# Row sends spread over the steps, a late transpose, and the attention state updated on VectorE

### What is the reference?

```python
h = _layernorm(x) * (1 + ca) + sa
q, k = softmax(q), softmax(k)                    # per head
k = (1.0 - smear) * k + smear * k_prev
attn = tril(einsum('bhid,bhjd->bhij', q, k) * mask)   # 8 heads decay by distance, 8 have no decay
o = einsum('bhij,bhjd->bhid', attn / (attn.sum(-1) + eps), v)
x = x + ga * _ln(silu(p) * o @ W_out)
h = _layernorm(x) * (1 + cb) + sb
logits = h @ Wg.T;  top 2 of 8 experts
x = x + gb * sum(top_w * (gelu(h @ W1[e].T + b1[e]) @ W2[e].T + b2[e]))
```

### What was edited?

Three things. A chunk's eight sends are issued two in each step, one ahead of the gate and one behind the keys (in the last chunk three, three and two as before, the first of each ahead of the gate). TensorE transposes the normalised tile behind the output projection and not ahead of the gate's transposes, and ScalarE takes it up behind the copy of the projection. And TensorE forms only the chunk's own products; VectorE masks them into a buffer of their own and, one step later, multiplies the batch's state by its decay and adds them, in two instructions of eight heads each. The state is then kept in four buffers, one for each batch, and updated in place.

```diff
-        state = sb("state", [P, B + 1, H, 32])
+        state = sb("state", [P, B, H, 32])
+        own_kv = sb("own_kv", [P, H, VW])
...
 # ScalarE, step
                     act.copy(gT[:, :, :], TA[:, 0:2 * P]).then_inc(s["gt"], 1)
-                    if z_there(n):
-                        act.activation(zT_all[:, (n + 6) * P:(n + 7) * P], TA[:, 384:512], ACT.Identity,
-                                       bias=1.0).then_inc(s["n_za"], 1)
...
                     until(act, s["y"], n)
+                    if z_there(n):
+                        until(act, s["n_zT"], n - 1)
                     act.copy(y_all[:, (n - 1) % 4, :], TA[:, 256:256 + D]).then_inc(s["yc"], 1)
+                    if z_there(n):
+                        act.activation(zT_all[:, (n + 6) * P:(n + 7) * P], TA[:, 384:512], ACT.Identity,
+                                       bias=1.0).then_inc(s["n_za"], 1)
...
 # GpSimd
-            SENDS = {0: (0, 1, 2), 1: (3, 4, 5), 2: (6, 7)}
-
-            def sends(c, b):
+            def sends(c, b, early):
                 if c > 0 and routed(c - 1):
-                    for i in SENDS.get(b, ()):
-                        send(c - 1 - BEHIND, i)
-                if c == NC - 1 and b == 3:
+                    if c < NC - 1:
+                        send(c - 1 - BEHIND, 2 * b + (not early))
+                    elif b < 3:
+                        for i in (3 * b,) if early else range(3 * b + 1, min(3 * b + 3, 2 * B)):
+                            send(c - 1 - BEHIND, i)
+                if c == NC - 1 and b == 3 and not early:
                     for i in range(6):
                         send(KNOWN - 1, i)
...
+                sends(c, b, True)
                 if n > 0:
                     gate(n - 1, (b - 1) % B)
...
-                sends(c, b)
                 if n + 2 < NT:
                     keys(n + 2)
+                sends(c, b, False)
...
 # VectorE
+            def carry(n, b):
+                until(dve, s["s1"], n + 1)
+                until(dve, s["o"], n + 1)
+                for half_ in range(2):
+                    own = state[:, b, 8 * half_:8 * half_ + 8, 0:VW]
+                    dve.scalar_tensor_tensor(own, own, cst[:, C_LAM + half_:C_LAM + half_ + 1],
+                                             own_kv[:, 8 * half_:8 * half_ + 8, :], ALU.mult, ALU.add).then_inc(s["st"], 1)
+
             def products(n):
                 until(dve, s["u"], n + 1)
-                dve.tensor_tensor(state[:, new_state(n), :, 0:VW], M[:, 0:2 * HV].rearrange("p (h w) -> p h w", w=VW),
+                until(dve, s["st"], 2 * n)
+                dve.tensor_tensor(own_kv[:, :, :], M[:, 0:2 * HV].rearrange("p (h w) -> p h w", w=VW),
                                   cst[:, C_BM:C_BM + 2 * HV].rearrange("p (h w) -> p h w", w=VW),
-                                  ALU.mult).then_inc(s["st"], 1)
+                                  ALU.mult).then_inc(s["s1"], 1)
...
                     queries(n + 1, nxt)
+                if 0 < n <= NT - B:
+                    carry(n - 1, (b - 1) % B)
                 if c < NC - 1:
                     products(n)
...
 # TensorE
             def from_state(n, b):
                 until(pe, s["oc"], n)
-                until(pe, s["st"], n - 3)
+                until(pe, s["st"], 2 * (n - 3))
                 for j in range(4):
-                    lhsT = state[:, old_state(n), 4 * j:4 * j + 4, :].rearrange("p h w -> p (h w)")
+                    lhsT = state[:, b, 4 * j:4 * j + 4, :].rearrange("p h w -> p (h w)")
...
             def g_back(n):
                 until(pe, s["oc"], n + 1)
-                until(pe, s["st"], carried(n + 1))
+                until(pe, s["s1"], carried(n + 1))
...
             def t_gate(n):
                 until(pe, s["gg"], n + 1)
                 until(pe, s["yc"], n)
+                if z_there(n):
+                    until(pe, s["n_za"], n - 1)
+                for i in range(2):
+                    ins = pe.transpose(TA[:, i * P:(i + 1) * P], gg[:, i * P:(i + 1) * P], ident)
+                ins.then_inc(s["tg"], 1)
+
+            def out_proj(n):
+                until(pe, s["gt"], n + 1)
+                for i in range(2):
+                    ins = pe.matmul(TA[:, 256:256 + D], gT[:, i, :], wo_sb[:, i, :], start=i == 0, stop=i == 1)
+                ins.then_inc(s["y"], 1)
                 if z_there(n + 1):
                     until(pe, s["n_zt"], n)
                     pe.transpose(TA[:, 384:512], nt[:, 3, :], ident).then_inc(s["n_zT"], 1)
-                for i in range(2):
-                    ins = pe.transpose(TA[:, i * P:(i + 1) * P], gg[:, i * P:(i + 1) * P], ident)
-                ins.then_inc(s["tg"], 1)
...
             def products(n, b):
                 until(pe, s["kw"], n + 1)
                 until(pe, s["av"], n)
-                if n >= B:
-                    until(pe, s["dl"], 1)
                 for i in range(2):
-                    mi = M[:, i * HV:(i + 1) * HV]
-                    if n >= B or i == 1:
-                        pe.matmul(mi, ident if i else dlam[:, :], state[:, old_state(n), 8 * i:8 * i + 8, 0:VW],
-                                  start=True, stop=False)
-                    ins = pe.matmul(mi, kf[:, b % 2, P:] if i else kw[:, :],
-                                    vs[:, b % 2, 8 * i:8 * i + 8, :], start=n < B and i == 0, stop=True)
+                    ins = pe.matmul(M[:, i * HV:(i + 1) * HV], kf[:, b % 2, P:] if i else kw[:, :],
+                                    vs[:, b % 2, 8 * i:8 * i + 8, :], start=True, stop=True)
                 ins.then_inc(s["u"], 1)
```

More of the change, by code:

```diff
@@ L250, in build @@
         room = Pm[:, :, :].rearrange("p h i -> p (h i)")
-        dlam = bcol[:, 0, :]
         bcol_row = bcol[0:1, :, :].rearrange("p i d -> p (i d)")
@@ L293, in build @@
                  "a_st a_mv a_ve a_rs a_y a_m a_st2 a_mv2 a_ve2 a_rs2 a_z a_zT a_za "
-                 "pqk pvp mx vv vp d e ep1 sp sum eps r rk k2 ka kb k1 kf kw tq tk qT qt qw kt sc pm o u dl st "
+                 "pqk pvp mx vv vp d e ep1 sp sum eps r rk k2 ka kb k1 kf kw tq tk qT qt qw kt sc pm o u s1 st "
                  "oc g dn av gg tg gt y yc "
@@ L347, in z_there @@
             return not isinstance(n, int) or 4 * AHEAD <= n + 6 < NT
[L349 to L355, removed]
         def carried(n):
@@ L422, in _ @@
             sp.wait_ge(s["o"], NT)
-            sp.wait_ge(s["st"], NT - B)
+            sp.wait_ge(s["st"], 2 * (NT - B))
             for i in range(2):
@@ L1118, in _ @@
             dve.tensor_tensor(epsk[:, :], own[:, 0:HD], deps[:, 0:HD], ALU.mult).then_inc(s["eps"], 1)
-            for n in range(B):
-                dve.tensor_tensor(state[:, old_state(n), HD:, DH], own[:, HD:], deps[:, HD:], ALU.mult).then_inc(s["eps"], 1)
+            for b in range(B):
+                dve.tensor_tensor(state[:, b, HD:, DH], own[:, HD:], deps[:, HD:], ALU.mult).then_inc(s["eps"], 1)
             for i, dst in enumerate((grow, move)):
@@ L1141, in _ @@
                         gates()
-                        dve.tensor_scalar_mul(dlam[:, :], ident, cst[:, C_LAM:C_LAM + 1]).then_inc(s["dl"], 1)
                         dve.memset(pad[:, 0:D + 1], 0.0).then_inc(s["init"], 1)
@@ L1473, in t_gate @@
                 until(pe, s["yc"], n)
-                if z_there(n + 1):
-                    until(pe, s["n_zt"], n)
-                    pe.transpose(TA[:, 384:512], nt[:, 3, :], ident).then_inc(s["n_zT"], 1)
+                if z_there(n):
+                    until(pe, s["n_za"], n - 1)
                 for i in range(2):
@@ L1482, in out_proj @@
                 until(pe, s["gt"], n + 1)
-                if z_there(n + 1):
-                    until(pe, s["n_za"], n)
                 for i in range(2):
@@ L1487, in out_proj @@
                 ins.then_inc(s["y"], 1)
+                if z_there(n + 1):
+                    until(pe, s["n_zt"], n)
+                    pe.transpose(TA[:, 384:512], nt[:, 3, :], ident).then_inc(s["n_zT"], 1)
             def keys(n, b):
```

### Where does the old version spend its time?

The page is one execution under the profiler, slowest core; times in us unless marked ns, Lnnn a source line. Parts: engine busy times, 40 slices in busy tenths (PEclk is TensorE's granted clock), DMA queues, the critical chain, the costliest instruction groups (busy, mean ns, idle before and its releaser), DMA issues.

```text
span 552.6 us, 14833 instructions
## 1 busy us (share of the span) xinstructions
PE 463.2 (84%) x4187; PEld 350.1 (63%) x4187; DVE 401.2 (73%) x1345; ACT 301.3 (55%) x872; POOL 348.2 (63%) x493
## 2 busy tenths in 40 slices
PE   5367794999999799889889999774989979999880
PEld 3134462666666476556656666453989969999780
DVE  7848754887887697688787697786656775565577
ACT  1143362777776666576576665633656535565440
POOL 1223362777778887887887987785755675545450
PEclk9678796999999989999989999895999999999996
DMA  9200071000000100100100100111222333222836
GB/s 306 63 10 20 11 310 53 11 21 12 20 13 26 35 20 22 39 22 21 39 22 21 41 20 28 33 36 50 69 69 60 87 99 84 69 70 65 245 107 187
DMA packets 33646, 35.03 MB, mean 63 GB/s; under 512 B 6189, under 2 KB 29200, under 8 KB 33184
## 3 DMA queue, kind: packets, MB, share of 16 engines
q1 hardware_dynamic: 26080, 20.39, 12.8%
q0 software_dynamic: 4320, 8.47, 4.6%
q10 hardware_dynamic: 3168, 5.23, 3.1%
HBM read 18.72 MB, written 11.61 MB: 55 GB/s over the span
## 4 chain that ended last, share of the span: by engine, by line
PE 42%; POOL 19%; DVE 13%; issue 10%; DMA 10%; ACT 3%; SPq 1%; DVEq 1%; ACTq 0%; POOLq 0%
PE SS L1595 7%; POOL expert_in L723 7%; DMA expert_out<-kp,state 4%; PE O L1606 4%; PE O L1453 4%; PE M L1606 3%; PE PV L1410 3%; DMA kp<-k 3%; PE SX L1431 3%; DMA state<-expert_in 2%; POOL nrs L682 2%; PE SX L1406 2%; PE O L1443 2%; PE M L1505 2%; POOL y_all L711 2%
## 5 line engine op out<-in xcount | busy, mean ns | idle before, releaser
L614 ACT ACTIVATE Pm<-SS,smallt 128x128 f32<-128x128 f32 x284 | 81.3, 369 | 71.9 <-PE SS L1595 71.9
L785 POOL DMA_INDIRECT expert_out<-kp,state x71 | 70.8, 998 | 63.4 <-DVE kp L1273 56.7
L1595 PE MATMUL SS<-zT_all 128*128 128x128 f32 x568 | 76.9, 279 | 0.0
L1595 PEld LDWEIGHTS SS<-zT_all 128*128 128x128 f32 x568 | 70.7, 196 | 0.0
L939 DVE TENSOR_TENSOR Pm<-SX,cst 128x1024 f32<-128x1024 f32 x32 | 39.1, 1223 | 18.0 <-PE SS L1431 17.7
L525 ACT ACTIVATE nt<-x_all,nshift,nrs 128x128 f32<-128x128 f32 x56 | 27.3, 487 | 43.0 <-POOL nshift L685 43.0
L1453 PE MATMUL O<-Pm,vs 128*17 128x128 f32 x1024 | 49.7, 288 | 0.0
L665 POOL TENSOR_TENSOR k<-ex,rk 128x256 f32<-128x256 f32 x32 | 20.8, 649 | 44.1 <-DVE rk L906 32.8
L1453 PEld LDWEIGHTS O<-Pm,vs 128*17 128x17 f32 x1024 | 19.9, 98 | 35.7 <-issue 32.6
L1410 PE MATMUL PV<-wcat,zT_all 128*128 128x512 f32 x64 | 39.8, 706 | 2.2 <-DVE count L1083 2.2
L1273 DVE TENSOR_SCALAR kp<-kp,state 128x128 f32<-128x128 f32 x71 | 23.0, 325 | 25.1 <-DVE kp L1266 22.7
(11 more groups left out here) (260 smaller groups left out, 1305.9 us busy)
## 6 DMA issues: line engine op xcount, KB each, us to landing
state<-expert_in SPq DMA_DIRECT2D x71, 65.0 KB
kp<-k SPq DMA_DIRECT2D x32, 112.0 KB, 2.1
x_all<-in_x_dram SPq DMA_DIRECT2D x8, 256.0 KB, 6.6
w1T<-in_W1T_dram SPq DMA_DIRECT2D x1, 2048.0 KB, 9.1
w2T<-in_W2T_dram SPq DMA_DIRECT2D x1, 2048.0 KB, 14.9
y_all<-expert_out ACTq DMA_DIRECT2D x4, 512.0 KB, 4.2
out_dram<-x_all SPq DMA_DIRECT2D x6, 256.0 KB, 2.5
expert_out<-kp,state POOLq DMA_INDIRECT x71
```

What stands on the lines that cost most here:

```text
L614: act.activation(hT[:, u % 2, k, :], S[u % 2][:, k * P:(k + 1) * P], ACT.Gelu, bias=smallt[:, bass.ds(e * 4 + k + SM_B1, 1)]).then_inc(s[" ...
L785: pool.indirect_dma_start(Y, bass.IndirectOffsetOnAxis(ap=xt[:, u, D + 1:D + 2].bitcast(I32), axis=0), ys[:, u, :], None, bounds_check=2 * ...
L1595: ins = pe.matmul(S[u % 2][:, k * P:(k + 1) * P], w1s[:, u % 4, k * P:(k + 1) * P], xT[:, u % 4, :], start=True, stop=True)
```

### How fast was the old version?

| | before |
|---|---|
| median of the runs | 555.65 us |
| the profiled execution's own time | 554.45 us |
| its span | 552.6 us |
| TensorE (PE) busy | 463.2 us, 84% |
| VectorE (DVE) busy | 401.2 us, 73% |
| GpSimd (POOL) busy | 348.2 us, 63% |
| ScalarE (ACT) busy | 301.3 us, 55% |
| mean granted TensorE clock | 0.932 |

### Faster or slower?

The edit cost 3.5% of the run time.

With the change the kernel takes 574.15 us (570.48 to 576.77, four runs) against 555.69 us before: a ratio of 1.0348, 95% interval 1.0256 to 1.0439. It is slower by 3.5%, where 546 us was forecast.

What follows compares the result with a forecast made beforehand. GpSimd was taken to pace the attention steps from the fourth chunk on, TensorE those before; 3 us from eight early steps and 7 us from 20 late ones gave 555.65 - 10 = 546 us, range 536 to 556.

Steps and rivals of the forecast that it cites:

- VectorE's addition: Attention steps: two added VectorE operations on 272 elements together, about 0.6 us a step, partly hidden by VectorE's 0.35 us wait.
- TensorE's 0.9 us a step: Attention steps: four state matmul passes a step removed; less VectorE's addition, about 0.4 us in eight early steps, 3 us.
- GpSimd's waits: 20 late attention steps: about 16 us of GpSimd waits, less than half coming back, since the early send delays the gate: 7 us.
- 46 sends in the last 200 us: Late attention steps: sends' issue gaps, about 0.3 us each, some 14 us, leaving GpSimd occupied about 180 of 200 us.
- The other side: Slower ending, 568 us: early send and addition lie on the step loop, half a microsecond in 20 steps, lower clock; chance 0.09.
- The expert stage: The expert stage was to give nothing; the change acts in the 32 attention steps.

### Why was the prediction wrong?

The main cause, outright: the two VectorE operations that scale and add the state read two SBUF tensors each, and they were put where GpSimd runs its large SBUF operations (affine product 1.0 us, SiLU product 0.7 to 0.8 us, affine sum 1.0 us). There an update waits until the GpSimd operation in progress is done, and often the next one too: 56 updates take 43.9 us, where 28 undisturbed pairs at about 0.6 us would take some 17 us. VectorE becomes the engine that sets the step, and GpSimd then waits for VectorE's row sums (22.3 us in 160 us, 5.1 us before). With the same two operations moved ahead of the gate's denominators they take 18.5 us and the kernel 545.15 us instead of 574.15; 25.4 us less update time made it 29.0 us faster, with nothing else changed in the kernel (the chip was another one, where the kernel before took 557.2 us against 555.69 us).

Point by point:

**VectorE's addition was put at about 0.6 us a step, from one row's mean.** This is the step that failed, and in the late steps the sum put nothing at all for it. As work it was right: an undisturbed pair takes about 0.6 us. What it measured in the late steps is about 2 us, and VectorE, 156.91 us busy in 200 us before, became the longest engine with 175.56 us. The mean of 0.56 us that it was taken from, an addition of two SBUF tensors, already held the wait: in the trace of before that operation takes 0.41 to 0.44 us in 25 of 32 steps and 0.78 to 1.24 us in seven; in the worst of them

```profile
193.35 1.24 DVE L917 TENSOR_TENSOR kf<-k,kp 128x256 f32<-128x256 f32 x1 [3.65 <-DMA kp<-k]
```

beside GpSimd's affine product, which began 0.05 us earlier:

```profile
193.30 1.00 POOL L698 TENSOR_TENSOR np<-nt,grow 128x384 f32<-128x384 f32 x1 [0.43 <-ACT nt L525]
```

The same operation ended 0.28 us after GpSimd's. The prediction asked what the update costs, and not what GpSimd does at its place in the step; the timeline of before had that too. The Trainium skill, SBUF — State Buffer, section "Who interferes with whom", names the pair: a VectorE instruction with two SBUF inputs contends with a GpSimd instruction that reads SBUF.

**TensorE's 0.9 us a step would be saved, 64 matmul passes in 16 steps.** They are gone, and the saving is real where the updates do not wait: with the state on TensorE and the other two parts of the change the kernel took 554.35 us, with the updates on VectorE behind the statistics 542.5 us. That is 11.9 us, where the sum had 3 us for it, net of the addition, and only in the early steps; the 16 steps from the thirteenth on shortened too, from 159.3 to 153.6 us by the starts of their first masking.

**The even sends and the late transpose would give back part of GpSimd's waits.** Those two parts alone made the kernel 0.7% faster (ratio 0.9934, 0.9888 to 0.9979), 3.5 us where the sum had 7 us. The mechanism held in part: TensorE's 10.3 us of waits for the normalised tile went away, and GpSimd's wait for the gate's input fell from 7.8 to 2.3 us in 160 us, but its wait for the row sums rose from 5.1 to 9.2 us, and TensorE's matmuls waited 7.9 us for the gate instead. A smaller slip: the sum counts 46 sends in the last 200 us of the steps, and the trace has 42 in that window, with gaps of 0.25 us; that is 11 us of gaps and not 14, and changes no term.

**The other side was named as 568 us, by the early send ahead of the gate and by 0.6 us ahead of the row sums.** The side came true, the mechanism did not. With the early send kept and the state on TensorE the kernel is not slower than before; and with the updates still ahead of the row sums, but ahead of the gate's denominators too, it takes 545.15 us. The lower clock that it named did come, 0.94 from 168 to 368 us against 0.97 before (means near the higher of its two levels, 2.4 GHz), while TensorE was busy 168.05 us there instead of 180.68; what that alone cost is not shown.

**The expert stage gives nothing.** It held: the attention steps end 19.8 us later in the trace, and the medians differ by 18.5 us.

The forecast of 546 us is close to what the change gives with the updates behind the statistics or ahead of the gate's denominators (542.5 and 545.15 us), but that is not the kernel that was forecast, and the nearness is partly luck: one gain was put too small and the other too large. The place in VectorE's order decided between about 2% faster and 3.5% slower.

Cutting the updates to 8 elements of 136, in the place that the change gave them, still left 35.8 us of busy time and 560.27 us in all, 15.1 us more than the full updates ahead of the gate's denominators. So the place weighs more than the amount of work. But the cut gave back 13.9 us for 8.1 us less update time, and where the other 5.8 us come from is open.

### What carries over to other kernels?

Before an elementwise operation moves to VectorE, look at how many of its inputs lie in SBUF and at what GpSimd runs in the same microseconds of the step: a wait behind GpSimd showed here as busy time and as a mean with a wide spread, not as a wait. Ask the trace for min, median and max of such an operation and not for its mean; here 0.35, 0.62 and 1.88 us. When it has slack, as the state had with three steps until its next use, put it where GpSimd issues sends or works on a few columns, and measure a second place before the idea is given up.

### What did the runs show of the hardware that was not expected?

- A VectorE operation that comes late can sit through two GpSimd operations in a row: an update that starts during the SiLU product ended 0.16 us after the affine sum behind it, 1.78 us in all. GpSimd's records of two such operations overlap by about 0.04 us. So the wait is not bounded by one operation. The longest, an addition of 128 x 256 that took 2.56 us instead of 0.41, began in one GpSimd operation and sat through three more.
- The wait hardly depends on the size of what waits: 8 elements a row took up to 1.76 us (0.22 us undisturbed), 136 elements up to 1.88 us (0.35 us undisturbed).
- Not every GpSimd instruction does it. Updates that ran beside a send's issue took 0.33 to 0.36 us with the updates behind the statistics. Nor were updates longer that lay wholly inside GpSimd's power of four columns: with the updates ahead of the gate's denominators they began 0.2 us into a record of 1.04 us and took 0.35 us each. The Trainium skill, SBUF — State Buffer, section "SBUF: two separate sides", has the pair of ports held for the whole instruction. Measured by the span of that record, the power did not hold it. VectorE's operations with one input in PSUM were not lengthened either: the mask of 128 x 1024 took at most 1.23 us in every kernel.
- It also goes the other way. With the updates ahead of the gate's denominators, GpSimd's product of 128 columns took 0.52 us where it began during an update, against 0.40 us alone.
